# Adapter and attention block: V and maxima products moved within the stretch between attentions, a third bank for maxima, 1024-wide exps in the last attention

**Profiler page.** The page is one execution under the profiler, slowest core; times in us unless marked ns, Lnnn a source line. Parts: engine busy times, 40 slices in busy tenths (PEclk is TensorE's granted clock), DMA queues, the critical chain, the costliest instruction groups (busy, mean ns, idle before and its releaser), DMA issues.

```text
span 583.0 us, 6837 instructions
## 1 busy us (share of the span) xinstructions
PE 512.9 (88%) x2535; PEld 282.4 (48%) x2535; DVE 342.1 (59%) x594; ACT 268.9 (46%) x476; POOL 122.2 (21%) x112
## 2 busy tenths in 40 slices
PE   6899567889999789989897999898979998896896
PEld 4666355312324557743245677333356763223784
DVE  2445544586877366678674666786746668733311
ACT  2445523412675333266752422667524227592521
POOL 0311540520230012232400122324001220000131
PEclk9999868556999969999999799999997999999899
DMA  9998634940013840010138400100492001000001
GB/s 290 372 407 267 197 104 135 254 98 2 1 56 110 220 105 1 0 38 2 55 110 227 97 1 1 37 2 1 146 232 57 1 1 37 2 1 1 0 1 36
DMA packets 43488, 53.95 MB, mean 93 GB/s; under 512 B 5888, under 2 KB 40448, under 8 KB 41536
## 3 DMA queue, kind: packets, MB, share of 16 engines
q1 hardware_dynamic: 41168, 51.03, 29.3%
q10 hardware_dynamic: 1712, 1.70, 0.9%
q0 software_dynamic: 576, 0.79, 0.5%
HBM read 37.62 MB, written 15.73 MB: 92 GB/s over the span
## 4 chain that ended last, share of the span: by engine, by line
PE 65%; DVE 13%; ACT 7%; DMA 4%; issue 3%; SPq 3%; POOL 1%; ACTq 1%; POOLq 0%; DVEq 0%
PE ps L747 11%; PE ps L670 10%; PE ps L697 9%; DVE negmax L1076 7%; PE ps L687 6%; PE ps L752 5%; ACT probs L852 5%; PE ps L729 4%; PE ps L634 3%; PE ps L733 2%; DMA dw_scr<-dw_out 2%; PE ps L522 2%; PE ps L648 2%; PE ps L718 1%; PE ps L533 1%
## 5 line engine op out<-in xcount | busy, mean ns | idle before, releaser
L1076 DVE TENSOR_REDUCE negmax<-ps 128x1 f32<-128x512 f32 x256 | 163.3, 683 | 63.4 <-PE ps L670 60.9
L852 ACT ACTIVATE probs<-ps 128x512 f32<-128x512 f32 x256 | 136.3, 601 | 89.8 <-PE ps L687 89.2
L670 PE MATMUL ps<-kst,qst 96*128 96x512 bf16 x256 | 103.4, 437 | 16.6 <-DVE negmax L1076 15.0
L687 PE MATMUL ps<-qst,kst 98*128 98x512 bf16 x256 | 87.1, 390 | 3.1 <-ACT probs L852 3.1
L697 PE MATMUL ps<-probs,vaug 128*32 128x512 f32 x512 | 69.1, 612 | 4.8 <-ACT probs L852 3.4
L1279 POOL TENSOR_TENSOR acts<-act,acts 128x512 fp32r<-128x512 f32 x32 | 41.1, 1285 | 132.8 <-ACT acts L864 132.8
L670 PEld LDWEIGHTS ps<-kst,qst 96*128 96x128 bf16 x256 | 22.7, 102 | 78.6 <-DVE negmax L1076 64.4
L687 PEld LDWEIGHTS ps<-qst,kst 98*128 98x128 bf16 x256 | 22.1, 99 | 72.8 <-ACT probs L852 53.1
L864 ACT CAST acts<-act 128x512 fp32r<-128x512 f32 x32 | 19.8, 620 | 59.7 <-DVE act L1153 59.7
L1153 DVE TENSOR_TENSOR act<-ps,sg 128x512 f32<-128x512 f32 x32 | 22.1, 691 | 40.0 <-PE ps L752 40.0
L747 PE MATMUL ps<-ys,gw 128*128 128x512 f32 x128 | 42.4, 456 | 1.7 <-ACT ys L844 1.7
(11 more groups left out here) (151 smaller groups left out, 656.4 us busy)
## 6 DMA issues: line engine op xcount, KB each, us to landing
dd_in<-in_L_cond_Wdu SPq DMA_DIRECT2D x8, 1024.0 KB, 7.9
dd_in<-in_L_cond_Wdd SPq DMA_DIRECT2D x7, 1024.0 KB, 7.6
qst<-qk_scr SPq DMA_DIRECT2D x7, 768.0 KB, 6.2
kst<-qk_scr SPq DMA_DIRECT2D x7, 768.0 KB, 9.0
qk_scr<-qs SPq DMA_DIRECT2D x8, 384.0 KB, 5.5
qk_scr<-ks SPq DMA_DIRECT2D x6, 384.0 KB, 6.2
xnat<-in_x SPq DMA_DIRECT2D x4, 512.0 KB, 6.8
qk_scr<-qs SPq DMA_DIRECT2D x8, 256.0 KB, 5.4
```

What stands on the lines that cost most here:

```text
L670: pe.matmul(ps[:, bank, :], qst[0:KMAX, h, t * P:(t + 1) * P], kst[0:KMAX, h, :], start=True, stop=True).then_inc(max_ready, 1)
L687: pe.matmul(ps[:, score_bank(b, t), :], kst[0:KALL, 4 * g + j, kt * P:(kt + 1) * P], qst[0:KALL, 4 * g + j, :], start=True, stop=True).the ...
L852: nc.scalar.activation(probs[:, s % NPR, j, :], ps[:, score_bank(b, t), :], ACT.Exp, scale=SCALE).then_inc(exp_done, 1)
L1076: nc.vector.tensor_reduce(negmax[:, h, t:t + 1], ps[:, bank, :], AX_X, ALU.max, negate=True).then_inc(max_read, 1)
```

**Starting point.**

| what | value |
|---|---|
| time, median of 3 runs | 587.27 us (586.88 to 588.28) |
| profiled execution: time, span | 584.81 us, 583.0 us |
| TensorE matmuls busy | 512.9 us, 88% of the span |
| TensorE weight loads busy | 282.4 us, 48% |
| VectorE busy | 342.1 us, 59% |
| ScalarE busy | 268.9 us, 46% |
| GpSimd busy | 122.2 us, 21% |
| mean granted TensorE clock | 0.917 of full speed |
| chain that ended last | PE 65%, DVE 13%, ACT 7%, DMA 4% |

**Computes.**

```python
# adapter, weights made per sequence from cond
down = relu(einsum('bld,bnd->bln', x, Wd_b) + bd)
x = x + einsum('bln,bdn->bld', down, Wu_b) + bu
# attention; rmsnorm(x) = x * rsqrt(mean(x * x) + 1e-6)
h = gamma_a * rmsnorm(x) + beta_a
q, k, v = split(h @ W_q.T), split(h @ W_k.T), split(h @ W_v.T)
attn = softmax(scale * einsum('bnqd,bnkd->bnqk', q, k), axis=-1)
x = x + alpha_a * (einsum('bnqk,bnkd->bnqd', attn, v) merged @ W_o.T)
# feed-forward
h = gamma_f * rmsnorm(x) + beta_f
x = x + alpha_f * (silu(h @ gate_w.T) * (h @ hidden_w.T) @ out_w.T + out_b)
```

**Change tried.** Five of the places in the list of the stretch between attentions are different. The fourth V product (`va3`) stands behind the second half of the output projection (`outp1`) instead of ahead of it, and the copy of the first V half stands ahead of `outp1`. The first group of maxima now has two entries and the second one (before: one and two). Two new names split a group of maxima into two places: `scored` is known to TensorE alone and `reduced` to VectorE alone. So TensorE makes the first group ahead of the residual update's place and VectorE reduces it after `back_sum`; the fourth group is made ahead of `back_low` and reduced behind it. The maxima of this stretch use banks 0, 1 and 2 in turn for all sequences but the first, instead of 0 and 1; bank 2 also holds the output projection before them and the transposed result after them, so two waits are added. In the last sequence's attention the scores from the third step on use the pairs of banks 2, 3 and 4, 5 instead of the five banks 6, 2, 3, 4, 5, and one exp reads two banks, 1024 elements.

```diff
+        RING = (0, 1, 2)
+        def max_bank(b, e):
+            return RING[e % 3] if b >= 1 and e < len(entries(-1)) else e % 2
+        def max_freed(b, e):
+            if b == 0:
+                return e - 1 if e >= 2 else None
+            return next((NENT * b + q + 1 for q in range(e - 1, -1, -1) if max_bank(b, q) == max_bank(b, e)), None)
...
-        FIRST_SOME = (1, 2, 1, 2, 1)
+        FIRST_SOME = (2, 1, 1, 2, 1)
...
-        MID = ['uturn3', 'bank_left', 'unorm3', 'va0', 'outp0', 'va1', 'va2', 'va3', 'vcopy0', 'outp1', 'vcopy1', 'xtwo', 'back_sum', 'before0', 'before1', 'back_rows', 'before2', 'before3', 'back_low', 'before4', 'gate0', 'hid0']
+        MID = ["uturn3", "bank_left", "unorm3", "va0", "outp0", "va1", "va2", "vcopy0", "outp1", "va3", "scored0", "xtwo", "vcopy1",
+               "back_sum", "reduced0", "before1", "back_rows", "before2", "scored3", "back_low", "reduced3", "before4", "gate0", "hid0"]
...
+        def wide(b, t):
+            return b == B - 1 and t >= 8
         def score_bank(b, t):
-            return (6, 2, 3, 4, 5)[(t - 8) % 5] if b == B - 1 and t >= 8 else 4 + t % 3
+            return 2 + (t - 8) % 4 if wide(b, t) else 4 + t % 3
         def score_before(b, t):
-            return max((q for q in range(t) if score_bank(b, q) == score_bank(b, t)), default=None)
+            some = [q for q in range(t) if score_bank(b, q) == score_bank(b, t)]
+            return None if not some else some[-1] + (wide(b, some[-1]) and some[-1] % 2 == 0)
...
                 def maxima(b, entry):
-                    bank = e % 2
-                    if e >= 2:
-                        pe.wait_ge(max_read, NENT * b + e - 1)
+                    bank = max_bank(b, e)
+                    if max_freed(b, e) is not None:
+                        pe.wait_ge(max_read, max_freed(b, e))
...
                 def s_before(f, first, i):
                     if i == 0:
                         pe.wait_ge(qk_r1, 4 * f + 4)
+                        if not first:
+                            pe.wait_ge(x2_ready, DC * f)
...
                 def s_result(b):
+                    if b < B - 1:
+                        pe.wait_ge(max_read, NENT * (b + 1) + len(entries(-1)))
...
                 def exps(b, s, j):
                     t = 4 * s + j
+                    if wide(b, t) and j % 2 == 0:
+                        return
                     sc.wait_ge(score_ready, 64 * b + t + 1)
-                    if j == 0 and s >= NPR:
+                    if j == (1 if wide(b, t) else 0) and s >= NPR:
                         sc.wait_ge(pv_done, STEPS * b + s - NPR + 1)
+                    if wide(b, t):
+                        nc.scalar.activation(probs[:, s % NPR, j - 1:j + 1, :], ps[:, score_bank(b, t) - 1:score_bank(b, t) + 1, :],
+                                             ACT.Exp, scale=SCALE).then_inc(exp_done, 2)
+                        return
```

More of the change, by code:

```diff
@@ L793, in _ @@
                          "qk": s_qk, "va": s_va, "before": s_before,
+                         "scored": s_before,
                          "step": lambda f, first, s: step(f, s), "scores": first_scores,
@@ L1172, in _ @@
                          "qksplit": s_qksplit,
-                         "affine": s_affine, "vcopy": s_vcopy, "before": s_before, "step": lambda f, first, s: step(f, s),
+                         "affine": s_affine, "vcopy": s_vcopy, "before": s_before, "reduced": s_before, "step": lambda f, first, s: step(f, s),
                          "entries": lambda f, first, s: [maxima(f, entry) for entry in entries(s)]}
```

**Outcome.** Change in run time: -0.93%.

The changed kernel takes 581.89 us (median of 13 runs, 579.22 to 586.28). The kernel before took 587.88 us in 13 runs of its own (585.12 to 590.53). The ratio, estimated from all these runs and not the quotient of the two medians (0.9898), is 0.9907, 95% interval 0.9883 to 0.9931: faster by 5.5 us, between 4.1 and 6.9. The forecast was 578.3 us.

A forecast was written before the change was run, and what follows sets the result against it. TensorE was taken to bound the stretch between attentions, except where it waits for the normalisation. Terms 0.9 + 0.5 + 0.9 + 1.0 = 3.3 us, less 0.3, three times: 9 us, giving 578.3 us, 8 in 10 between 573.5 and 583.5.

The forecast's parts named there:

- The way to the other side: Last attention: each of 14 wide steps waits one more exp, 0.5 us, 7 us in all; 591 us; slower by over 0.3%: 0.05.
- The fourth V product, 0.9 us per stretch: Between attentions: the fourth V product leaves the path ahead of the second output projection and lies under VectorE's residual updates; 0.9 us.
- The row scaling 0.5 us earlier: Between attentions: two maxima products fill the wait after the residual updates, reductions run during GpSimd's root; scaling about 0.5 us earlier.
- The maxima ahead of the square sums, a cost of 0.3 us: Between attentions: the new maxima hold up the square sums by 0.3 us, taken off the 3.3 us gain.
- The gate product 0.9 us nearer to the scaling: Row scaling to gate product: with a third bank only the seventh product waits; about 2.4 us instead of 3.26, gain 0.9.
- The slow clock, 1 us per stretch: TensorE between attentions: shorter gaps should give back about 1 us of the slow clock, three times.
- Nothing counted at the far end: Feed-forward's end, around the last output product and result product: the forecast's sum has no term there.
- The wide exps, nothing: Last attention: at most 0.5 us to gain before TensorE bounds, but pairs of banks are released later, so nothing counted.

**Why the prediction held, and which of its steps were off.**

**The main cause.** The kernel became faster because TensorE reaches the feed-forward's first product, the gate product, sooner in each of the three stretches between attentions. From the last transpose of the values to the gate product took 47.49 us in all before and takes 41.62 us now, 5.87 us less; the whole profiled span shrank by 5.6 us (583.0 to 577.4). Two more profiled kernels with the same code in these stretches took 41.92 and 42.00 us. The measured times say 587.88 to 581.89 us, ratio 0.9907 (0.9883 to 0.9931).

Two things bring it. The larger by the times is the V product's move. Made alone in the kernel before, with two banks for the maxima and their old places, it took 583.07 us, ratio 0.9913 (0.9881 to 0.9945), and 3.5 us less up to the gate products. By the times alone this move is not told apart from the whole change; what the rest adds is read from the trace, where the three stretches are 44.00 us with the V move alone and 41.62 with all. The smaller is the maxima's third bank: with it and the maxima's new places but the old V place, the kernel took 586.46 us, ratio 0.9968 (0.9939 to 0.9998), and 2.05 us less up to the gate products. The new places do harm without the third bank: with every move, 512-wide exps and only two banks the kernel took 588.62 us, ratio 0.9993. The V product's gain is still in that trace, but the distance from row scaling to gate product was 4.03 us, where the kernel before has 2.70 and the changed one 2.11.

**The forecast of 578.3 us, range 573.5 to 583.5, faster.** Direction and range held. The gain was put at 9 us over a baseline of 587.27 us; 5.5 us came (4.1 to 6.9). Up to the gate product the terms made 2.0 us per stretch, 6.0 in all, and 5.87 us came; that this is so close is partly luck, as two terms were too high and two too low. The 3 us of recovered clock did not come beside it. The way to the other side that was named as the strongest, half a microsecond lost in each of the 14 wide steps, 7 us in all and 591 us, did not come either: the wide exps cost 0.93 us in the whole last attention. Term by term:

*The fourth V product, 0.9 us per stretch.* Right: transpose to residual update went from 6.17 to 5.30 us, 0.87 us each, and 5.31 us with this move alone. It was idle TensorE time that was filled: VectorE's update takes 1.41 us, the moved product's records 1.02 us beneath it.

*The row scaling 0.5 us earlier.* Somewhat too high, and not by the reductions' new place. From the end of the square sums to the scaling it took 2.77, 2.77 and 2.56 us before, and 2.07, 2.46 and 2.52 us after, a mean of 0.35 us less. Some 0.23 us of that lie ahead of the four transposes of the roots: the third maxima product stood ahead of them and waited for a reduction to free its bank. Behind the second attention, in the kernel before:

```profile
320.37 0.61 PE L670 MATMUL ps<-kst,qst 96*128 96x512 bf16 x1 [0.36 <-DVE negmax L1076]
...
320.77 1.06 PE L614 MATMUL ps<-ident,rst 128*128 128x128 f32 x4
```

From the end of the square sums to these transposes took 1.60, 1.60 and 1.39 us before and 1.30 or 1.31 now. But the third bank in the old order has 1.30 or 1.31 us too, and the V move alone, with two banks and the old places, has 1.39, 1.30 and 1.39 us; in its second stretch that third product took 0.39 us instead of 0.61. The other 0.12 us is clock: the transposes take 1.05 to 1.11 us at half clock and 0.65 us at full, and they were at full clock in the one stretch with 2.07 us.

*The maxima ahead of the square sums, a cost of 0.3 us.* It did not show. Residual update to square sums took 2.12 or 2.13 us before and after. The square sums themselves, for which no term stood, got shorter: 2.39, 2.01 and 1.98 us before, 1.98 us in all three after.

*The gate product 0.9 us nearer to the scaling.* The mechanism was right and the size was not: 2.70 to 2.11 us, 0.59 us each, 1.8 us in all. The 3.26 us of before had been taken from the place in the chain where the gate product follows its predecessor (325.20 us); the timeline has its first matmul at 324.64, which is 2.70 us after the scaling. The mechanism is shown by the kernel with all moves and two banks, which needs 4.03 us, and by the kernel before with a third bank alone, which has 2.12 us in the old order. That last number also says that the maxima's new places bring nothing at this point. In the old order with the third bank TensorE then waits 0.26 and 0.37 us for the low part of the activations; with the new places these waits are not there. By the times the third bank alone is not told apart from the kernel before (586.67 us, ratio 0.9976, interval 0.9947 to 1.0006), and bank and new places together, without the V move, are worth 1.9 us (586.46 us, ratio 0.9968, interval 0.9939 to 0.9998).

*The slow clock, 1 us per stretch.* This term failed most. Between the square sums and the gate product the granted clock was 0.50, 0.50 and 0.52 before and 0.80, 0.65 and 0.57 after, so it did fall later. But what follows the gate product, up to the result product (the transposes of the finished rows), shrank by only 1.12 us over the three stretches together, and unevenly: +0.67, -0.40 and -1.39 us. Even that is not shown to be the change's: two profiled kernels with the same code there took 0.59 and 1.74 us more than the changed one. In the last sequence the clock fell early: the square sums took 3.38 us at 0.54 instead of 1.99 at 1.00, in code that the change does not touch. The changed kernel with 512-wide exps again had 1.99 us there, and two kernels with 512-wide exps and the old V place had 2.48 and 2.39 us. So the clock falls there without the wide exps too; whether they make it likelier is open. The Trainium skill, "TensorE: Matmul & The Clock Gate", Part 1, says that there are only two levels, 1.2 and 2.4 GHz, and that the point of change varies between runs; the traces agree (values between 0.5 and 1.0 are stretches with both levels in them).

*Nothing counted at the far end.* This came out, by a balance that the forecast did not have. With the third bank TensorE no longer waits 0.57 us for a reduction ahead of the last output product. But the residual update there stands behind VectorE's last two reductions and the split of the turned maxima, and these start at the same distance behind their products as before. Behind the second attention, in the kernel before:

```profile
364.96 1.29 DVE L1076 TENSOR_REDUCE negmax<-ps 128x1 f32<-128x512 f32 x2 [0.94 <-PE ps L670]
365.70 0.28 PE L661 MATMUL ps<-ident,negmax 128*16 128x128 f32 x1 [0.57 <-DVE negmax L1076]
...
367.27 1.39 DVE L1159 SCALAR_TENSOR_TENSOR xb<-ps,conds,xb 128x512 f32<-128x512 f32 x2
```

In both traces the update starts 2.31 us after those reductions start (364.96 to 367.27 before, 359.86 to 362.17 after). So TensorE only comes earlier to the same wait: from the end of the last output product to the result product the distance grew from 2.78, 2.77 and 2.69 to 3.31, 3.31 and 2.97 us, 1.35 us in all.

*The wide exps, nothing.* They cost 0.93 us. The last attention, from the last result product before it to the last transpose, took 43.07 us before and 44.00 us with them, and 43.06 us when the exps alone were made 512 wide again. The timeline of the changed kernel on ScalarE has a gap behind every fourth wide exp:

```profile
504.06 3.90 ACT L879 ACTIVATE probs<-ps 128x1024 f32<-128x1024 f32 x4 [0.50 <-PE ps L708]
508.27 3.90 ACT L879 ACTIVATE probs<-ps 128x1024 f32<-128x1024 f32 x4 [0.31 <-issue]
512.49 3.90 ACT L879 ACTIVATE probs<-ps 128x1024 f32<-128x1024 f32 x4 [0.32 <-issue]
516.71 3.90 ACT L879 ACTIVATE probs<-ps 128x1024 f32<-128x1024 f32 x4 [0.32 <-issue]
```

Its chain that ended last shows what closes the loop in two such steps (start, us, what):

```profile
505.40 0.55 PE ps L708 x2
505.95 0.03 ACTq L877
505.98 0.03 ACT probs L879
506.00 0.05 issue
506.05 0.60 PE ps L708 x2
506.65 1.00 PE ps L718 x8
507.65 0.97 PE ps L708 x4
508.62 0.99 PE ps L718 x8
```

Two scores (L708) are done, the next two wait for the end of one wide exp, the value product (L718) stands behind them and the next four scores behind that. In every second step the four scores take 1.32 us on TensorE instead of 1.04, and then ScalarE waits 0.31 us. Sixteen wide exps took 16.55 us (504.06 to 520.61), thirty-two 512-wide ones in the kernel before 15.89. With the same four banks but 512-wide exps, each releasing its own bank, 32 exps took 15.88 us without a gap and the last attention 43.07 us. So it is not the number of banks. It is the wide exp that frees both its banks at its end; width and release in pairs were not parted. About 0.7 of the 0.9 us lie in this tail; the rest lies ahead of it, where the first exp of a pair also waits for the second score, a share that no run took apart.

The width itself gains almost nothing: a wide exp follows the last by (3.90 - 1.02)/3 = 0.96 us, and two narrow ones take 2 x (15.89 - 0.60)/31 = 0.99 us. The Trainium skill, "ScalarE: Activation LUTs", What ACT_TABLE_LOAD costs, gives 186 ns and 0.833 ns per element for an ACTIVATE with immediate scale and bias, and says that back-to-back ones overlap by about 93 ns. The trace agrees on the lengths (0.60 and 1.02 us for 512 and 1024 elements). An estimate from that page's figures is that a pair made one spares 186 - 93 = 93 ns; here 0.03 us were spared, and the measurement decides.

**What stays open.** The V move alone measured 5.1 us faster (3.2 to 7.0), but the part of it that comes out the same in every stretch is 2.6 us in the trace; the trace gives 3.5 us up to the gate product, and what the rest of the measured gain is stays open. By the last attention's rows the changed kernel with 512-wide exps should be 0.9 us faster still; it measured 582.53 us against 581.89, and both intervals are far wider than that.

**What to carry to other kernels.**

When an independent product is put ahead of urgent work on an in-order engine, ask which reduction frees its bank and where that reduction stands in the other engine's order: with two banks it stood behind a 1.41 us operation and cost the whole gain, with three it stood ahead of it. Move independent work to the place where the engine idles anyway, and check that what it used to hide (here a wait ahead of the last product) is not simply met again at the next join. Before making an instruction wider, measure start to start what two narrow ones cost back to back, not the length of one: here the width spared 0.03 us a pair, and the wide exps, each of which frees two buffers at once, cost 0.9 us in all.

**What the runs showed of the hardware that was not expected.**

Runs of the same code differ by about 1% here (585.12 to 590.53 us for the kernel before), and two profiled runs show one place where such a difference arises. The front of the kernel up to the first attention's last transpose is the same code in the changed kernel and in the same kernel with 512-wide exps, and took 192.25 and 198.35 us. At the end of the last transpose of the condition weights they were 2.6 us apart (60.25 and 62.87 us, at a granted clock of 1.00 and 0.97 up to there), at the first exp 2.75 us. In the 30 us from the first exp on the granted clock was 0.77 and 0.61. So without any change of code the front alone differed by 6.1 us, as much as the whole change brings. The clock is not shown to be the whole of it: what else differed in the first 60 us stays open.
